# Rounding the rest columns to their high part on GpSimd instead of ScalarE, in a cross-attention kernel

### What does this kernel compute?

```python
q = heads(hidden_states @ W_q)
k_t = heads(text_ehs @ W_k)
v_t = heads(text_ehs @ W_v)
scores_t = jnp.einsum('bhsd,bhtd->bhst', q, k_t) * attn_scale
probs_t = jax.nn.softmax(scores_t, axis=-1)
text_out = jnp.einsum('bhst,bhtd->bhsd', probs_t, v_t)
...
attn_scores = jnp.einsum('bhsd,bhnd->bhsn', q, k_ip) * attn_scale
qsem = jnp.einsum('bhst,bte->bhse', probs_t, text_ehs)
qsem = _l2norm(qsem)
ip_n = _l2norm(ip_ehs)
sem = jnp.einsum('bhse,bne->bhsn', qsem, ip_n)
fused = attn_scores + SEM_SCALE * sem
probs_ip = jax.nn.softmax(fused, axis=-1)
probs_ip = probs_ip * spatial_mask[None, None, :, None]
ip_out = jnp.einsum('bhsn,bhnd->bhsd', probs_ip, v_ip)
...
out = text_out + IP_SCALE * ip_out
out = out @ W_out + b_out
out = out + residual
```

### Which lines change?

GpSimd, which made only the low rest part, now makes both. It waits for the exponentials itself (and for the earlier transposing DMA that reads the same buffer), multiplies the rest columns by a column of ones into float16, waits for its own product, and subtracts. ScalarE's copy goes. A column of ones is set once at the start.

```diff
+        unit = sb("unit", [P, 1])
...
             nc.gpsimd.memset(tiny[:], 1e-36).then_inc(half_ready, 1)
+            nc.gpsimd.memset(unit[:], 1.0).then_inc(half_ready, 1)
...
-            pool.wait_ge(half_ready, 2)
+            pool.wait_ge(half_ready, 3)
...
             def rest_low(i, par, g):
 
                 parts = e_rest[:, par].rearrange("p a (l h t) -> p a l h t", l=2, h=2)
+                pool.wait_ge(e_ready, i + 1)
+                if not (known(i) and i < 2):
+                    pool.wait_ge(ld_rT[par], (i - par) * 8)
+                rest = e[:, g, :, 0:32].rearrange("p (a h) t -> p a h t", a=2)
+                nc.gpsimd.tensor_tensor(parts[:, :, HI], rest,
+                                        unit[:].rearrange("p (a h t) -> p a h t", a=1, h=1).broadcast_to([P, 2, 2, 32]),
+                                        ALU.mult).then_inc(rest_hi, 1)
                 pool.wait_ge(rest_hi, i + 1)
-                nc.gpsimd.tensor_tensor(parts[:, :, LO], e[:, g, :, 0:32].rearrange("p (a h) t -> p a h t", a=2),
+                nc.gpsimd.tensor_tensor(parts[:, :, LO], rest,
                                         parts[:, :, HI], ALU.subtract).then_inc(rest_lo, 1)
...
-            def rest_high(i, par, g):
-
-                parts = e_rest[:, par].rearrange("p a (l h t) -> p a l h t", l=2, h=2)
-                act.wait_ge(e_ready, i + 1)
-                if not (known(i) and i < 2):
-                    act.wait_ge(ld_rT[par], (i - par) * 8)
-                copy(parts[:, :, HI], e[:, g, :, 0:32].rearrange("p (a h) t -> p a h t", a=2)).then_inc(rest_hi, 1)
...
             exps(0, 0, 0, 0)
-            rest_high(0, 0, 0)
...
-                        rest_high(i + 1, 1 - par, (g + 1) % NG)
```

### Where does the old version spend its time?

How to read it: one execution, slowest core, us unless ns; L and a number is a source line. 1 busy time by engine, 2 the same in 40 slices (tenths; PEclk the granted TensorE clock), 3 DMA queues, 4 the chain that set the end, 5 groups by cost and what they waited for, 6 DMA issues and landing times.

```text
span 804.2 us, 24513 instructions
## 1 busy us (share of the span) xinstructions
PE 706.0 (88%) x7773; PEld 594.6 (74%) x7773; DVE 652.1 (81%) x2522; ACT 585.5 (73%) x1657; POOL 449.5 (56%) x506
## 2 busy tenths in 40 slices
PE   4995857798999999999999999999999999999784
PEld 2663837677887878787888888878888878888662
DVE  4574876888888888888888888888888888888862
ACT  2132559877888888888888888888888888888740
POOL 3210011666666666666666666666666666665553
PEclk9997879999999999999999999999999999999987
DMA  8584243555665565656666676666665555665421
GB/s 318 222 203 153 67 105 80 130 139 136 148 145 146 143 145 137 146 141 146 147 151 147 149 153 144 152 149 149 150 148 141 146 138 143 148 148 133 102 66 53
DMA packets 187938, 114.78 MB, mean 143 GB/s; under 512 B 149016, under 2 KB 165416, under 8 KB 187888
## 3 DMA queue, kind: packets, MB, share of 16 engines
q1 hardware_dynamic: 187888, 114.15, 56.9%
HBM read 57.38 MB, written 20.97 MB: 97 GB/s over the span
## 4 chain that ended last, share of the span: by engine, by line
PE 46%; DVE 21%; issue 12%; ACT 11%; DMA 5%; POOL 3%; SPq 1%; DVEq 1%; ACTq 0%; POOLq 0%
PE ps L1317 12%; PE ps L1344 11%; DVE area L1065 6%; ACT area L701 5%; ACT area L812 5%; PE ps L1362 5%; PE ps L1305 4%; PE ps L1270 3%; DVE area L1045 3%; PE ps L1329 2%; PE ps L1353 2%; DVE area L878 2%; PE ps L1293 2%; DMA area<-area 2%; PE ps L1279 2%
## 5 line engine op out<-in xcount | busy, mean ns | idle before, releaser
L812 ACT ACTIVATE area<-ps,area,row_c 128x150 f32<-128x150 f32 x640 | 256.2, 487 | 1.3
L701 ACT ACTIVATE area<-ps 128x512 f16<-128x512 f32 (+4 forms) x400 | 172.2, 431 | 93.4 <-PE ps L1293 33.1
L1344 PE MATMUL ps<-t_main,area 128*128 128x187 f16 x1920 | 187.4, 247 | 14.4 <-ACT area L701 13.0
L1344 PEld LDWEIGHTS ps<-t_main,area 128*128 128x128 f16 x1920 | 160.5, 98 | 31.7 <-issue 26.6
L596 POOL TENSOR_TENSOR area<-area 128x128 f16<-128x128 f32 x160 | 67.9, 424 | 202.0 <-ACT area L701 194.6
L1065 DVE CUSTOM_DVE_ANT_0 area<-ps,area 128x150 f32<-128x150 f32 x640 | 161.2, 309 | 15.4 <-PE ps L1353 15.1
L1317 PE MATMUL ps<-wo_hl,area 128*128 128x320 f16 x960 | 154.2, 304 | 13.4 <-DMA area<-area 12.1
L1293 PE MATMUL ps<-xT,wq_hl 128*128 128x128 f16 x2400 | 148.5, 223 | 13.0 <-DMA xT<-x_hl 12.9
L1293 PEld LDWEIGHTS ps<-xT,wq_hl 128*128 128x128 f16 x2400 | 141.8, 100 | 14.9 <-issue 11.2
L1045 DVE TENSOR_REDUCE area<-ps 128x4 f32<-128x600 f32 x160 | 124.6, 779 | 29.5 <-PE ps L1305 23.9
L1056 DVE TENSOR_TENSOR area<-ps,area 128x512 f16<-128x512 f32 x160 | 110.0, 688 | 35.1 <-ACT area L701 34.2
(11 more groups left out here) (109 smaller groups left out, 820.4 us busy)
## 6 DMA issues: line engine op xcount, KB each, us to landing
area<-q_back SPq DMA_DIRECT2D x128, 160.0 KB, 3.2
x_in<-in_x SPq DMA_DIRECT2D x32, 320.0 KB, 3.2
q_back<-area SPq DMA_DIRECT2D x32, 320.0 KB, 2.2
area<-in_x SPq DMA_DIRECT2D x32, 320.0 KB, 3.0
out<-area SPq DMA_DIRECT2D x32, 320.0 KB, 2.3
area<-area SPq DMA_TRANSPOSE x224, 2.3
area<-in_L_xattn_W_k SPq DMA_DIRECT2D x2, 1280.0 KB, 11.2
area<-in_L_xattn_W_v SPq DMA_DIRECT2D x1, 2560.0 KB, 17.7
```

Source lines behind the costliest of these rows:

```text
L701: return nc.scalar.activation(o, i, ACT.Copy, scale=scale)
L812: last = nc.scalar.activation(e[:, g, j, :], src, ACT.Exp, bias=s_bias[:, par, j // 2, j % 2:j % 2 + 1], scale=row_c[:, u:u + 1])
L1344: nc.tensor.matmul(ps[:, BANK_N + pr, hh * W:(hh + 1) * W], eT[:, par, e_part, j * P:(j + 1) * P], t_main[:, t_part, b, g * HG + j, :], st ...
```

### What were the times without the change?

| what | value |
|---|---|
| median of 3 runs (802.98 to 808.29) | 808.17 us |
| profiled execution: time, span | 805.96 us, 804.2 us |
| TensorE (PE) busy | 706.0 us, 88% |
| VectorE (DVE) busy | 652.1 us, 81% |
| ScalarE (ACT) busy | 585.5 us, 73% |
| GpSimd (POOL) busy | 449.5 us, 56% |
| chain that ended last | PE 46%, DVE 21%, issue 12%, ACT 11%, DMA 5%, POOL 3% |
| line 596, the low rest part, GpSimd | 160 times, 424 ns each |

### Faster or slower?

The kernel now needs 0.95% more time.

| | before | changed |
|---|---|---|
| median of 6 runs | 807.96 us (802.98 to 808.47) | 813.59 us (812.61 to 818.58) |
| ratio | 1 | 1.0095, 95% interval 1.0060 to 1.0129 |
| profiled execution: time, span | 805.96 us, 804.2 us | 812.77 us, 811.0 us |
| ScalarE busy | 585.5 us | 547.7 us |
| GpSimd busy | 449.5 us | 508.4 us |

The kernel became a little slower: the interval of the ratio lies above 1. ScalarE lost 38 us of busy time, GpSimd gained 59.

A forecast was written before the change was run, and what follows sets the result against it. The prediction took TensorE to bound the kernel, at 90% or more in the steady part; 0 to -3 us from ScalarE and 0 to +3 us from GpSimd gave likeliest 807.5 us, 801.5 to 815.0 us in 8 cases of 10.

The forecast's parts named there:

- the 0 to 3 us put down for it: ScalarE's copy removed behind the exponentials in 160 steps: about 50 us less work, 0 to -3 us in the end time.
- GpSimd's product costs 0.42 us and fits into its wait for the exponentials: GpSimd's added product, 160 times, some 68 us, was to fit into its 132.6 us wait for the high part.
- the term of 0 to 3 us from GpSimd: GpSimd's added product ends the low rest part 0.15 us later; claimed cost in the end time 0 to +3 us.
- the later transposing DMA of the rest: After the low rest part, this DMA starts 0.15 to 0.25 us later; TensorE showed no wait for it.
- The way to slower that was named: GpSimd's product holds VectorE's chain or delays xT's DMA by 0.4 us in each of 32 tiles: 821 us.
- the sum: Whole kernel: 0 to -3 us from ScalarE plus 0 to +3 us from GpSimd, likeliest time 807.5 us.
- a late DMA of xT: The new product delays xT's DMA, for which TensorE waited once, by 0.4 us in each of 32 tiles: 821 us.

### Why the prediction missed the loss

The main cause of the measured loss (1.0095, interval 1.0060 to 1.0129) is the product added to GpSimd's list in three of the five steps of a tile, steps 0, 1 and 4, taken together: with the high part given back to ScalarE in these three, and GpSimd still making it in the other two, the ratio fell to 1.0028 (1.0008 to 1.0048), some 70% of the loss. Given back in steps 0 and 1 it stayed at 1.0091, in steps 0 and 4 at 1.0100, and in any one of the three at 1.0075 to 1.0112. No one of them is the cause alone, and the return is gone when either step 1 or step 4 stays with GpSimd; whether step 0 matters is not shown, as no run gave back steps 1 and 4 alone. Each of these runs puts the copy back and takes the product out at once; that the product is what costs is read from the traces.

What the traces show of how: each step's rest parts end 0.10 to 0.27 us later after the exponentials (means of the five steps between 240 and 720 us), and two things stand behind them. First, VectorE's tail, which leads to the next maxima, exponentials and scores: its first product is held until GpSimd's low text part, queued behind step 4's rest parts, has ended (303 to 426 ns), and its second until step 0's new product has ended (242 to 330 ns); the tail grew from 3.15 to 3.37 us. Second, the transposing DMA of the image weights, queued on SyncE behind the rest's of step 1: TensorE reached the image product 0.26 us later after its scores. That the products share the loss is shown by the runs; how much of it each has, and how much goes by either way, is not. Against the second way speaks that with this DMA issued ahead of the rest's in both kernels, which closes that gap, the change cost as much as without (0.93 points); by the intervals it could still be up to half of the loss. By one execution of each kernel, giving steps back moved the mean tile by 0.17 us at most towards the kernel before (20.77 us there, 21.04 in the changed one, 20.87 with all three given back; with step 0 alone it was 21.19, in the slowest of its six runs), while runs of one kernel differ by up to 8 us.

Point by point:

- That the removed copy of 0.31 us in ScalarE would give back next to none of its 50 us held within the 0 to 3 us put down for it, but at their top: where this copy is gone from step 1, TensorE's work from the scores of that step to the products of step 0's rest parts was 0.09 us a tile shorter, 3 us in all.
- That GpSimd's product costs 0.42 us and fits into its wait for the exponentials was right in size: 0.41 us, and GpSimd's wait at this place fell from 132.6 to 95.9 us in 480. But the fit was read in one step only, the first of a tile, with the residual's bias behind it. Behind the rest parts of the last step stand an inverse norm of 1.95 us and the low text part of 1.40 us, and there 0.14 us passes on to VectorE.
- The step that failed is the term of 0 to 3 us from GpSimd: it took the product as lost in GpSimd's wait, and the delay behind it as free. The two gaps measured 0.21 and 0.26 us a tile; less the 0.09 that ScalarE gave back, that is 0.38, as against 0.37 by which a tile grew in the same stretch. Over all steady tiles the growth was 0.27 us, some 8 us in 31 tiles, and the profiled execution grew by 6.8. By all runs, giving back the product in steps 0, 1 and 4 returned 0.67 points, about 5 us.
- As a part of that term, the later transposing DMA of the rest was to cost nothing, as TensorE showed no wait for it. For the rest's DMA that is so, but for one wait of 0.5 us. The next DMA on the same queue is the image weights', issued 1.30 us after the rest's, and TensorE's weight loads waited for that one already before the change, 5.2 us in 22 waits. A wait that small in each tile means no slack: after the change it was 10.9 us, with 5.2 us of the products themselves. Whether this longer wait is a part of the lost time is not shown, as the loss was the same with this DMA issued first in both kernels.
- The way to slower that was named had the right mechanism in its first half, VectorE's chain held by GpSimd's operations, but at 0.4 us a tile and 821 us it was priced too high, and it stood beside the sum and not in it: the tail grew by 0.22 us. Its second half, a late DMA of xT, did not come: the changed kernel shows no such wait between 240 and 720 us.
- The measured 813.59 us lies within the stated 801.5 to 815.0 us. That is owed to the width of the range: the sum put the change at nothing, give or take 3 us, and the loss was 5.6 us by the medians.

The Trainium skill, page "SBUF — State Buffer", sections "SBUF: two separate sides" and "Who interferes with whom", says that a VectorE instruction with two SBUF inputs contends with a GpSimd instruction that reads SBUF, and that the one that comes second is blocked until the other has ended. The trace agrees: VectorE's first tail product, with two SBUF inputs, ended 0.08 to 0.11 us after GpSimd's low text part in 24 of 24 tiles before (0.30 us long in the mean) and 23 of 24 after (0.43 us). VectorE's subtraction of 128x512, with one input in PSUM and one in SBUF, took 687 ns before and 688 after.

What stays open: why giving back one or two of the three steps returned no time that can be told from the spread, and all three returned 70%. In the profiled executions of all kernels with steps given back the first tile took 22.6 us against 21.26 in the changed kernel. The kernel before, with only the image weights' DMA issued first, had 22.78 as well, so this may be the state of an execution rather than of a kernel; 1.3 us of such a fixed part would hide much of a small return, but the kernel with all three steps given back has it too. And issuing the image weights' DMA ahead of the rest's gained 0.65% without the change and 0.67 points with it, so this order, though it closes the gap that the change opened (1.11 to 0.73 us), is a gain of its own and no measure of what the change lost there.

### What carries over to other kernels?

Before moving work to an idle engine, list what stands behind it in that engine's order in every step of the loop, and what stands behind its result in the DMA queue: here 0.14 us of delay passed through a norm and a low part to VectorE, and through one DMA to the next. A wait that occurs once in each tile and lasts 0.2 us is a place without slack, however small its sum. An experiment that closes a gap needs the same edit in the kernel before: the reordering gained as much there, and the changed kernel alone would have had it credited to the wrong cause.

### What did the runs show of the hardware?

VectorE's product of 80 columns with two SBUF inputs took 0.24 us when nothing stood against it and 0.26 to 0.49 us when a GpSimd operation was under way, ending about 0.10 us after that. Two small transposing DMAs on one queue are issued 1.30 us apart, and one lands 2.31 us after its issue, so the second of two lands 1.30 us later for being queued behind the first. A GpSimd product with a broadcast operand of one column costs 408 ns for 128 elements, no more than a subtraction of two full ones (420 ns).
